# The patch matmuls of a vision tower with the weights stationary, images packed before they are gathered, and all slots unrolled

### What does this kernel compute?

```python
def tok(img, W, b, token, pos):
    patches = img.reshape(Bn, C, N_P, P, N_P, P)
    patches = patches.transpose(0, 2, 4, 1, 3, 5).reshape(Bn, N_P * N_P, IN_DIM)
    tokens = jnp.einsum('bsd,hd->bsh', patches, W) + b
    cls = jnp.broadcast_to(token[None, :, :], (Bn, 1, HID))
    return jnp.concatenate([cls, tokens], axis=1) + pos
def attn(x):                      # one scan step; k, v, q are projections of x
    mem = jnp.einsum('bd,bde->be', q_t, state)
    new_state = DECAY * state + LR * jnp.einsum('bd,be->bde', k_t, v_t)
def ffn(x):
    routing_input = x.mean(axis=1)
    logits = relu(routing_input @ r_w1 + r_b1) @ r_w2 + r_b2
    sel = argmax(softmax(logits))
    ...                           # for each of 3 head layouts: gqa(x, *params[i], nkv), kept where sel == i
h = tok(x); h = h + attn(layernorm(h)); h = h + ffn(layernorm(h))
```

### What does the change do?

The patch projection has the weights stationary and 196 columns of patches moving, so its result has the tokens in columns. ScalarE copies that result to a tile, and two transposes give rows of tokens again. An image is loaded to 84 partitions (channel, row in a patch, half of the patch rows), ScalarE packs all 14 columns of a patch in two copies, and three DMAs gather the packed tile into the 126 partitions; the shift DMAs go. Image 0 is packed ahead of the weights. All slots are unrolled, slots before the first maxima have plans of their own on TensorE, VectorE and ScalarE, the main plans change their order (the statistics become a step of their own), and the weight sets are built in three slots instead of one. The diff is cut to its core.

```diff
-def run_slots(engine, slot, lag):
-
-    for n in range(PEEL):
-        slot(Image(n // RING, n % RING))
-    with engine.Fori(PEEL // RING, B // RING) as turn:
-        for u in range(RING):
-            slot(Image(turn, u))
-    for n in range(B, B + lag):
+def run_slots(slot, lag):
+
+    for n in range(B + lag):
         slot(Image(n // RING, n % RING))
...
-        img = [sb(f"img{j}", [KROWS, N * H]) for j in range(IMGS)]
-        cols = [sb(f"cols{j}", [KROWS, STEPS, SP]) for j in range(2)]
+        img = [sb(f"img{j}", [ROWS * HALVES, LINES * H]) for j in range(IMGS)]
+        packed = [sb(f"packed{j}", [ROWS * HALVES, P, SPOTS]) for j in range(2)]
+        cols = [sb(f"cols{j}", [KROWS, HALVES, STEPS, SPOTS]) for j in range(2)]
+        h0t = sb("h0t", [D, SP])
...
-            sp.wait_ge(img_padded, IMGS)
-
-            def shift(b):
-                place = img[b.ring % IMGS]
-                sp.wait_ge(img_in[b.ring % IMGS], IMG_DMAS * b.use(IMGS))
-                for g in range(1, SHIFTS):
-                    width = N * H - g * STEPS
-                    sp.dma_start(place[g::SHIFTS, 0:width],
-                                 place[0::SHIFTS, g * STEPS:N * H]).then_inc(img_shifted[b.ring % IMGS], 16)
+            sp.wait_ge(img_padded, 2)
+
+            def gather(b):
+                sp.wait_ge(packed_ready, b.i + 1)
+                if b.has(2):
+                    sp.wait_ge(patches_done, b.i - 1)
+                for g in range(SHIFTS):
+                    steps = min(STEPS, P - g * STEPS)
+                    sp.dma_start(cols[b.ring % 2][g::SHIFTS, :, 0:steps, :],
+                                 packed[b.ring % 2][:, g * STEPS:g * STEPS + steps, :]).then_inc(gathered[b.ring % 2], 16)
...
 
             def load(b):
                 if b.has(IMGS):
-                    sp.wait_ge(cols_ready, b.i - IMGS + 1)
+                    sp.wait_ge(packed_ready, b.i - IMGS + 1)
                 for c in range(C):
-                    src = image[bass.ds(b.i, 1), c, :, :].rearrange("a (i p) w -> (a p) i w", p=P)
-                    r0 = SHIFTS * P * c
-                    sp.dma_start(img[b.ring % IMGS][r0:r0 + SHIFTS * P:SHIFTS, 0:N * H].rearrange("p (i w) -> p i w", w=H),
-                                 src).then_inc(img_in[b.ring % IMGS], 16)
+                    sp.dma_start(img[b.ring % IMGS][c * P * HALVES:(c + 1) * P * HALVES, :],
+                                 image[b.i, c, :, :].rearrange("(i p) w -> p i w", p=P)).then_inc(img_in[b.ring % IMGS], 16)
 
             def ffn_weights(i):
                 set_of = sets[:, i * 4 * D:(i + 1) * 4 * D].rearrange("p (w e) -> p w e", w=4)
-                plan = [(shift, shifted), (stack_up, n.back(STACKED)), (store, n.back(STORED)),
-                        (load, n)]
+                plan = [(gather, n.back(GATHERED)), (stack_up, n.back(STACKED)), (store, n.back(STORED)), (load, n)]
                 for step, b in plan:
                     if b.exists():
                         step(b)
-                if isinstance(n.round, int) and 3 <= n.i < 3 + len(KV):
-                    ffn_weights(n.i - 3)
-                if isinstance(n.round, int) and n.i == 3 + len(KV):
+                if 2 <= n.i < 2 + len(KV):
+                    ffn_weights(n.i - 2)
+                if n.i == 2 + len(KV):
                     routing_weights()
-            run_slots(sp, slot, STORED)
+            run_slots(slot, STORED)
...
-            def build_sets():
-                pool.wait_ge(ffn_in, 16 * 16)
-                for i, n in enumerate(KV):
+            def build_set(i):
+                if i == 0:
+                    pool.wait_ge(ffn_in, 16 * 16)
+                for n in KV[i:i + 1]:
...
-                if isinstance(n.round, int) and n.i == ROUTED - 2:
-                    build_sets()
-            run_slots(pool, slot, TOPPED)
+                if ROUTED - len(KV) <= n.i < ROUTED:
+                    build_set(n.i - ROUTED + len(KV))
+            run_slots(slot, TOPPED)
...
             pe.wait_ge(pads_ready, 1)
             pe.wait_ge(picks_ready, 1)
             pe.wait_ge(w_tok_ready, 1)
-            pe.wait_ge(w_vo_ready, 1)
-
-            def patches(b, t):
-                if t == 0:
-                    pe.wait_ge(cols_ready, b.i + 1)
-                    if b.has(1):
-                        pe.wait_ge(h0_ready, b.i)
-                    last_qk = b.back(PROJECTED + 1 - PATCHED)
-                    if last_qk.exists():
-                        pe.wait_ge(lo_ready, last_qk.i + 1)
+
+            def patches(b):
+                pe.wait_ge(gathered[b.ring % 2], GATHER_DMAS * b.use(2))
+                if b.has(1):
+                    pe.wait_ge(h0_ready, b.i)
+                last_qk = b.back(PROJECTED + 1 - PATCHED)
+                if last_qk.exists():
+                    pe.wait_ge(lo_ready, last_qk.i + 1)
                 for s in range(STEPS):
-                    last = nc.tensor.matmul(ps[0:T, CX, t * D:(t + 1) * D],
-                                            cols[b.ring % 2][:, s, t * T:(t + 1) * T], w_tok[0:KROWS, s, :],
+                    last = nc.tensor.matmul(ps[:, CX, 0:N * N], w_tok[0:KROWS, s, :], cols[b.ring % 2][:, :, s, :],
                                             start=(s == 0), stop=(s == STEPS - 1))
-                if t == 1:
-                    last.then_inc(patches_done, 1)
+                last.then_inc(patches_done, 1)
+
+            def turn_patches(b):
+                pe.wait_ge(h0t_ready, b.i + 1)
+                for t in range(2):
+                    last = nc.tensor.transpose(ps[0:T, CX, (2 + t) * D:(3 + t) * D], h0t[:, t * T:(t + 1) * T], ident[:, :])
+                last.then_inc(rows_done, 1)
 
             def turn_normed1(b):
                 pe.wait_ge(norm1_done, b.i + 1)
                 if b.has(1):
                     pe.wait_ge(u_ready, b.i)
+                else:
+                    pe.wait_ge(w_vo_ready, 1)
                 for t in range(2):
                     last = nc.tensor.transpose(ps[:, CY, t * T:(t + 1) * T], xhat1[b.ring % 2][:, t, :], ident[0:T, 0:T])
                 last.then_inc(turned1, 1)
...
                 pe.wait_ge(z_ready, b.i + 1)
-                routing = b.back(ROUTED - TURNED)
-                if routing.ring % BATCH == 0 and routing.exists():
-                    pe.wait_ge(hid_ready, batch_of(routing))
...
                                  start=True, stop=True).then_inc(hid_done, 1)
 
             def route_logits(b):
-                turned = b.back(TURNED - ROUTED)
-                if not turned.exists():
-                    pe.wait_ge(hid_ready, batch_of(b))
+                pe.wait_ge(hid_ready, batch_of(b))
                 for j in range(BATCH):
                     at = 400 + j * len(KV)
                     last = nc.tensor.matmul(ps[0:1, MIX, at:at + len(KV)], hidden[:, j:j + 1], r_w2[:, :],
...
                 routing = n.back(ROUTED) if n.back(ROUTED).ring % BATCH == 0 else Image(-1, 0)
                 plan = [
                     (max_scores, maxed, 0), (key_scores, mixing, 0),
-                    (attend_out, added), (turn_top, topped), (turn_normed1, turned), (patches, patched, 0),
-                    (mix_values, ending, 1),
+                    (turn_top, topped), (turn_normed1, turned), (attend_out, added), (patches, patched),
+                    (project_z, turned), (mix_values, ending, 1),
                     (max_scores, maxed, 1), (key_scores, mixing, 1),
-                    (patches, patched, 1), (project_z, turned), (row_mix, ending), (route_hidden, routing),
+                    (turn_patches, patched), (scores, turned), (row_mix, ending), (route_hidden, routing),
                     (max_scores, maxed, 2), (key_scores, mixing, 2),
-                    (scores, turned), (route_logits, routing), (project_v, topped), (turn_normed2, added),
-                    (turn_mixed, ending), (mix_values, mixing, 0),
+                    (turn_normed2, added), (project_v, topped), (route_logits, routing), (turn_mixed, ending),
+                    (weigh, turned), (mix_values, mixing, 0),
                     (max_scores, maxed, 3), (key_scores, mixing, 3),
-                    (project_qk, projected), (weigh, turned), (project_out, ending),
+                    (project_qk, projected), (project_out, ending),
                 ]
-                for step, b, *which in plan:
+                filling = [
+                    (patches, patched), (turn_normed1, turned), (attend_out, added), (turn_patches, patched),
+                    (project_z, turned), (route_hidden, routing), (scores, turned), (route_logits, routing),
+                    (project_qk, projected), (weigh, turned), (turn_normed2, added),
+                ]
+                for step, b, *which in filling if n.i < MAXED else plan:
                     if b.exists():
                         step(b, *which)
-            run_slots(pe, slot, ENDING)
```

(103 more changed lines are left out.)

### What does the profiler show before the change?

One profiled execution on the slowest core, in us unless ns is written; L12 is line 12 of the kernel. 1 busy time (PEld: TensorE's weight loads), 2 busy tenths in 40 slices (PEclk: granted clock), 3 DMA queues, 4 the chain that ended last, 5 costly groups with the idle time before them and its releaser, 6 DMA issues.

```text
span 882.5 us, 28135 instructions
## 1 busy us (share of the span) xinstructions
PE 821.0 (93%) x9136; PEld 688.8 (78%) x9136; DVE 609.8 (69%) x1960; ACT 550.8 (62%) x1300; POOL 309.2 (35%) x840
## 2 busy tenths in 40 slices
PE   3778799999999999999999998999999999999996
PEld 2657688788888888888888887888888888876774
DVE  3234687777777777777777775777777777778672
ACT  1343457666767677666667774766676667756564
POOL 1364544333433334333433332343344424331100
PEclk9796899999999999999999998999999999999899
DMA  7883776566665656566665755567566656223220
GB/s 164 215 225 113 202 215 189 170 193 185 188 189 181 197 175 191 180 191 188 189 187 177 206 169 159 164 182 199 183 187 189 183 179 206 88 85 126 85 89 19
DMA packets 127080, 150.13 MB, mean 170 GB/s; under 512 B 11710, under 2 KB 121422, under 8 KB 121550
## 3 DMA queue, kind: packets, MB, share of 16 engines
q1 hardware_dynamic: 125250, 147.67, 56.9%
q10 hardware_dynamic: 1676, 0.57, 0.5%
HBM read 30.99 MB, written 6.46 MB: 42 GB/s over the span
## 4 chain that ended last, share of the span: by engine, by line
PE 74%; DVE 9%; issue 6%; POOL 3%; DMA 3%; SPq 2%; POOLq 1%; ACT 1%; DVEq 0%; ACTq 0%
PE ps L433 15%; PE ps L599 10%; PE ps L550 9%; PE ps L576 4%; PE ps L581 4%; PE ps L479 4%; PE ps L522 4%; PE ps L537 3%; PE ps L459 3%; PE ps L631 3%; PE ps L523 2%; PE ps L615 2%; DVE top L816 2%; DVE stats L729 1%; PE ps L468 1%
## 5 line engine op out<-in xcount | busy, mean ns | idle before, releaser
L816 DVE TENSOR_REDUCE top<-ps 99x2 f32<-99x394 f32 x512 | 264.9, 558 | 103.3 <-PE ps L550 102.7
L939 ACT ACTIVATE prob<-ps 99x396 f32<-99x396 f32 x512 | 227.3, 496 | 99.3 <-PE ps L581 94.6
L433 PE MATMUL ps<-w_tok,cols 126*99 126x128 f32 x1280 | 175.6, 289 | 2.6 <-ACT cols L894 2.5
L433 PEld LDWEIGHTS ps<-w_tok,cols 126*99 126x99 f32 x1280 | 155.1, 176 | 9.2 <-issue 2.9
L894 ACT ACTIVATE cols<-img 126x588 f32<-126x588 f32 (+1 forms) x128 | 135.3, 1058 | 10.3 <-DMA img<-img 10.2
L550 PE MATMUL ps<-stack 64*99 64x198 f32 x1024 | 111.2, 296 | 10.8 <-DVE top L816 3.7
L550 PEld LDWEIGHTS ps<-stack 64*99 64x99 f32 x1024 | 64.6, 162 | 68.7 <-issue 40.5
L576 PE MATMUL ps<-top_rows,pick_rows 64*99 64x198 f32 x1024 | 114.5, 255 | 1.6 <-ACT prob L939 1.5
L599 PE MATMUL ps<-prob,v_ones 99*32 99x198 f32 (+1 forms) x2048 | 113.9, 340 | 0.4 <-ACT prob L939 0.4
L581 PE MATMUL ps<-stack 64*99 64x198 f32 x1024 | 113.6, 253 | 0.0
L576 PEld LDWEIGHTS ps<-top_rows,pick_rows 64*99 64x99 f32 x1024 | 85.3, 163 | 3.8 <-ACT prob L939 2.2
(11 more groups left out here) (146 smaller groups left out, 1513.9 us busy)
## 6 DMA issues: line engine op xcount, KB each, us to landing
stack<-qk SPq DMA_DIRECT2D x256, 198.0 KB, 2.8
img<-in_x SPq DMA_DIRECT2D x192, 150.1 KB
img<-img SPq DMA_DIRECT2D x64, 449.4 KB
img<-img SPq DMA_DIRECT2D x64, 448.5 KB
out<-h SPq DMA_DIRECT2D x64, 49.5 KB
out<-h SPq DMA_DIRECT2D x64, 49.0 KB
w_rows<-in_L_tok_W SPq DMA_DIRECT2D x1, 294.0 KB, 3.3
sets<-in_L_ffn_wo SPq DMA_DIRECT2D x3, 64.0 KB
```

The source lines that it names most:

```text
L433: last = nc.tensor.matmul(ps[0:T, CX, t * D:(t + 1) * D], cols[b.ring % 2][:, s, t * T:(t + 1) * T], w_tok[0:KROWS, s, :], start=(s == 0), ...
L816: nc.vector.tensor_reduce(top[:, c // 4, first:first + 2], columns, AX.X, ALU.max, negate=True).then_inc(m_read, 1)
L939: nc.scalar.activation(prob[:, c, :], ps[0:T, E0 + c % 2, 0:CHUNK], ACT.Exp, scale=DK ** -0.5).then_inc(exp_done, 1)
```

### How fast was the old version?

| quantity | value |
|---|---|
| time, median of 3 (lowest to highest) | 875.6 us (872.46 to 876.5) |
| profiled execution: its own time, its span | 884.24 us, 882.5 us |
| TensorE busy, share of the span | 821.0 us, 93% |
| VectorE busy | 609.8 us, 69% |
| ScalarE busy | 550.8 us, 62% |
| GpSimd busy | 309.2 us, 35% |
| mean granted TensorE clock | 0.974 |
| patch matmuls (line 433), 1280 records | 175.6 us, 289 ns each |
| column copies (line 894), 128 | 135.3 us, 1058 ns each |
| VectorE maxima (line 816), 512 | 264.9 us, 558 ns each |

### What did the forecast say?

The prediction took TensorE to bound the full slots. From 875.6 us it subtracted 32 us for the patch matmuls and 15 us for the fill, giving about 828 us, range 806 to 860.

### Faster or slower?

The kernel now needs 2.6% less time.

The kernel now takes 851.67 us (median of 6, 847.72 to 857.46) against 874.93 us: a ratio of 0.974, 95% interval 0.970 to 0.978, 23 us less. The two profiled executions lie further apart, 846.0 and 882.5 us of span, since one was the quickest of its six runs (847.72 us) and the other, at 884.24 us, slower than all six of the kernel before; sizes in time are therefore taken from medians, and the traces say where they lie.

A forecast was written before the change was run, and what follows sets the result against it.

The forecast's parts named there:

- shorter patch matmuls in full slots: TensorE's patch projection in full slots: new matmuls and transposes save 0.6 us a slot, about 32 us over some 53 slots.
- the fill: Slots before the first score maxima: reordered normalisation, spread weight sets and early image 0 give 15 us.
- any shorter stream of matmuls there shortens the slot: Full slots, 400 to 800 us: TensorE busy 389.49 of 400 us, so fewer matmuls shorten each slot of about 12.5 us.
- The saving: Patch work on TensorE per slot: old 2.59 us, new about 1.7 plus about 0.3, so 0.6 us less.
- The forecast's transfer sizes: Image loading: shift transfers of 898 KB an image become gathers of 461 KB.
- ScalarE's price: ScalarE per slot: packing about 0.7 us longer, one more copy of 0.34; 8.4 becomes about 9.4 of 11.9 us.
- The strongest rival: Every slot: longer ScalarE packing delays exponents, TensorE waits 1 us, clock falls; about 885 us, chance of slower 0.09.
- forecast 2: Start of the kernel: packing image 0 early, with the other fill changes, should give 2 us.
- forecast 1.2: Fill: moving the second normalisation behind the token work, with the other fill changes, gives about 1.2 us in each of 11 slots.
- the quick turn that the forecast started from: Fill before the change: one turn from token add to token add takes 6.73 us, including the second normalisation.

### Why the forecast gain was twice the measured one

The forecast was 828 us: 32 us from shorter patch matmuls in full slots and 15 us from the fill (the slots ahead of the first score maxima), on the ground that TensorE bounds the full slots and no other engine becomes the last to finish. Measured were 851.67 us, 23 us less than before. Direction and range held; the forecast gain was twice too large. That the time fell in the range 806 to 860 was partly luck: two gains that the forecast did not have, 10 to 13 us together, made up for a part of what the patch matmuls failed to give. Without them it would have been some 862 to 865 us, an estimate from 851.67 us and the 4.3 and 8.8 us of the two gains below (5.9 of the 8.8 lay in the full slots).

**Main cause of the measured outcome.** The 23 us come mostly from the fill, the routing wait and the loop. The patch matmuls gave almost nothing in full slots: their 0.39 us a slot went into a new wait for VectorE. A plain slot (one without routing) took 12.05 us before and 12.02 us after. With only the value projection put ahead of the transposes that wait, the new kernel took 836.66 us, 15 us less, and a plain slot 11.71 us.

**The step that failed: "any shorter stream of matmuls there shortens the slot, as long as nobody else becomes the last to finish".** That condition was tested by busy shares alone: VectorE had 297 of 400 us. But a slot is held by a chain between two points, here from the matmuls of the second score maxima to the transposes of the second normalisation, which wait for VectorE's mix. Before, TensorE had 4.54 us of steps between them (586.96 to 591.50 in its trace). The change took out the second patch run (1.17 us), the z projection (0.34) and the value projection (0.44) and put two transposes (0.30) there; with the scores 0.08 cheaper that leaves 2.8 us of TensorE's own work, from 605.13 to about 607.9 in the trace of after. VectorE's maxima, token add, second normalisation, reciprocal and mix run from 605.60 to 608.10 us there, and the transposes start at 608.25. The last key scores ahead of them used to take 0.47 us up to the next start and now take 0.78, 0.31 more, of which the listing names 0.25 as the wait. Step by step, means over the plain slots of both traces from start to next start, the patch work saves 0.40 us, the wait costs 0.31, and all other steps together come out 0.05 dearer.

**A term was mis-sized too.** The saving was put at 0.6 us a slot. The removed side was summed from busy times, 1.26 + 1.33 us, which contain the modelled end of the last matmul; the added side was counted from start to next start. By starts the old patches cost 1.18 + 1.17 us and the new work 1.66 + 0.30 us, as forecast, so 0.39 us was there to be had, 20 and not 32 us in 53 slots. With the wait covered, a plain slot of the new kernel took 11.71 us, 0.34 us less than before. The Trainium skill (Perfetto Trace Analysis, "Tensor Engine Instruction (MATMUL, LD_WEIGHTS)") says that the profiler estimates the end of a matmul rather than observing it; the trace agrees in that the ten new matmuls carry 1.83 us while the next one starts after 1.66. The forecast's transfer sizes mix two units (898 KB and 461 KB; by the profile's page 897.9 and 450.2 KB), and nothing hung on them.

**ScalarE's price was right, and TensorE did not wait for it.** Its two packs took 1.39 us each and its copy 0.34; it was busy 76% of the full slots, and the listing names no wait of TensorE for it there. The strongest rival, exponents late by 1 us and a lower clock, did not come: the granted clock was 1.00. TensorE did wait in three slots of four, but for VectorE and some 0.3 us.

**The fill was about right.** The first maxima start 14.7 us earlier in the traces, for a forecast of 15, and 13.6 us earlier than in the old kernel with its loop unrolled (95.3 us). The parts fit as well: the first token add comes 1.9 us earlier (forecast 2), and the nine turns from there to the tenth take 1.4 us less each (forecast 1.2). But the quick turn that the forecast started from hardly fell, from 6.73 to 6.41 us; the slow turns, of 9 to 11 us, became turns of at most 8.6 us. With the main plans in the fill slots the new kernel took 872.6 us, so the fill plans are worth 20.9 us against the new main order.

**Two gains were not forecast.** Unrolling alone took the kernel before from 876.15 to 871.89 us, 4.3 us. The loop's jump left 3.33 us without a matmul, and the granted clock was 0.53 in the 7 us after it. The Trainium skill (Runtime: NRT & Kernel Launch, "Instruction fetch mechanics") says that a taken branch to code outside the fetched window stalls for a fetch. The trace shows the idle time and that straight code lacks it; that it was a fetch is not shown. Second, the scores had waited for the routing layer, though only the logits need it, and the change takes that wait away as well. Moving that wait, and the logits behind two other steps, took the unrolled old kernel from 871.89 to 863.11 us, 8.8 us.

**The sum.** 4.3 and 8.8 us account for 13.1 of the gain. From 863.11 to 851.67 us are 11.4 more. The traces of these two kernels lie 14.1 us apart: the first maxima start 10.3 us earlier (92.0 and 81.7 us), the slots from there to the first maxima of the 53rd image take 5.9 us less (634.4 and 628.4 us), and the rest takes 2.2 us longer. So the fill explains most of it, and the full slots hold at most some 6 us of the 20 that the shorter patches had freed; slots with routing, which lack the new wait, fell from 12.62 to 12.42 us. How much of the fill's gain belongs to the shorter patches, the gathers, the early first image and the spread weight sets was not tried apart.

### What carries over to other kernels?

A bounding engine's saved work counts only as far as the next wait in its order: for each place where work is taken out, compare what the other engines must finish between the same two points, and move independent work into the gap. Measure both sides of a swap from start to next start, never one by busy time and the other by starts. A wait that sits on an earlier instruction than the one that needs it, and a loop that jumps once, are worth looking for in the listing of waits before any arithmetic is cut.

### What did the runs show of the hardware?

What a TensorE step took up to the next start went with the step behind it. The z projection took 0.34 us ahead of the transposes of the mix (612.96 to 613.30 in before), but 0.43 us ahead of the value matmuls with 32 columns of weights (615.91 to 616.34 in after), with no wait of a matmul listed. The transposes of the mixed values did the same: 0.26 us ahead of the value matmuls (603.72 to 603.98 in before), 0.18 us ahead of the weighing (608.89 to 609.07 in after). One jump of a loop took 3.33 us without a matmul, and the stretch after it ran at a mean granted clock of 0.53, so nearly all at 1.2 GHz. Why either is so was not tried.
